# Weights of an expert split two tiles ahead of its first, halves in successive tiles, and its loads issued in two parts

**Profiler page.** How to read it: one execution, slowest core, us unless ns; L and a number is a source line. 1 busy time by engine, 2 the same in 40 slices (tenths; PEclk the granted TensorE clock), 3 DMA queues, 4 the chain that set the end, 5 groups by cost and what they waited for, 6 DMA issues and landing times.

```text
span 915.8 us, 15415 instructions
## 1 busy us (share of the span) xinstructions
PE 784.3 (86%) x3592; PEld 570.2 (62%) x3594; DVE 576.6 (63%) x1154; ACT 372.2 (41%) x641; POOL 306.4 (33%) x234
## 2 busy tenths in 40 slices
PE   3799999989985889888999986989999989999800
PEld 1677888878652434464877765767677767777700
DVE  3745553268686526676676666667776776767448
ACT  3432232221243441104556555556565656555400
POOL 1000000015745100001465553555655555556400
PEclk9899999999997899899999998999999999999965
DMA  9607300050115112101588887788898888877588
GB/s 343 257 1 267 79 1 1 0 207 1 47 47 186 56 46 58 46 25 58 95 233 214 202 242 228 190 219 184 227 239 182 225 237 193 219 175 171 94 248 324
DMA packets 55115, 138.88 MB, mean 152 GB/s; under 512 B 7536, under 2 KB 7664, under 8 KB 54576
## 3 DMA queue, kind: packets, MB, share of 16 engines
q1 hardware_dynamic: 37088, 94.99, 28.7%
q0 software_dynamic: 18000, 43.54, 25.6%
HBM read 99.72 MB, written 38.80 MB: 151 GB/s over the span
## 4 chain that ended last, share of the span: by engine, by line
PE 61%; DVE 14%; DMA 12%; issue 4%; ACT 3%; POOL 2%; DVEq 1%; SPq 1%; ACTq 0%; POOLq 0%
PE ps L732 14%; PE ps L734 13%; PE ps L733 13%; PE ps L747 6%; DMA w_big<-in_down_dram 5%; DMA work<-h_rows,stage 4%; PE ps L910 3%; PE ps L875 3%; PE ps L976 2%; PE ps L759 2%; PE ps L727 2%; DMA expert_sums<-scratch,stage 1%; DVE w_big L1389 1%; DMA w_big<-in_wmod_dram 1%; DVE w_qh L1473 1%
## 5 line engine op out<-in xcount | busy, mean ns | idle before, releaser
L479 POOL DMA_INDIRECT expert_sums<-scratch,stage x80 | 163.2, 2040 | 147.2 <-ACT scratch L689 136.9
L732 PE MATMUL ps<-hi_ring,xgT_hi 128*128 x320 | 137.0, 428 | 8.9 <-DVE w_big L1389 6.8
L459 POOL DMA_INDIRECT work<-h_rows,stage x81 | 81.2, 1003 | 148.6 <-DVE stage L1352 72.7
L734 PE MATMUL ps<-hi_ring,xgT_lo 128*128 x320 | 126.7, 396 | 0.0
L733 PE MATMUL ps<-w_big,xgT_hi 128*128 x320 | 126.3, 395 | 0.0
L1389 DVE TENSOR_TENSOR w_big<-w_big,hi_ring (+1 forms) x64 | 112.2, 1758 | 4.8 <-issue 4.8
L649 ACT ACTIVATE hi_ring<-w_big (+1 forms) x64 | 94.6, 1482 | 28.4 <-SPq L355 20.8
L693 ACT ACTIVATE work<-work 128x256 f32<-128x256 f32 x80 | 33.3, 416 | 122.7 <-DVE work L1427 122.7
L419 POOL TENSOR_TENSOR xs<-xs,scratch 128x512 f32<-128x512 f32 x12 | 15.7, 1314 | 198.4 <-DVEq L1241 198.4
L732 PEld LDWEIGHTS ps<-hi_ring,xgT_hi 128*128 128x128 f32 x320 | 60.7, 190 | 31.0 <-issue 21.5
L732 PE MATMUL ps<-hi_ring,actT_hi 128*128 x160 | 66.9, 418 | 4.5 <-DVE actT_lo L1435 2.8
(11 more groups left out here) (221 smaller groups left out, 1511.7 us busy)
## 6 DMA issues: line engine op xcount, KB each, us to landing
w_big<-in_gate_dram SPq DMA_DIRECT2D x32, 512.0 KB, 5.6
w_big<-in_up_dram SPq DMA_DIRECT2D x32, 512.0 KB, 6.7
w_big<-in_down_dram SPq DMA_DIRECT2D x32, 512.0 KB, 8.5
expert_sums<-scratch SPq DMA_DIRECT2D x1, 4352.0 KB, 17.1
xs<-in_x_dram SPq DMA_DIRECT2D x4, 1024.0 KB, 10.4
h_rows<-work SPq DMA_DIRECT2D x4, 1024.0 KB, 4.2
expert_sums<-scratch SPq DMA_DIRECT2D x16, 256.0 KB, 2.0
w_qh<-expert_sums SPq DMA_DIRECT2D x8, 512.0 KB, 9.9
```

The costliest lines, as they stand in the source:

```text
L459: pool.indirect_dma_start(out=xg[:, par, :], out_offset=None, in_=h2_dram, in_offset=bass.IndirectOffsetOnAxis(ap=stage[:, par, 0:1], axis ...
L479: pool.indirect_dma_start(out=acc_dram[par], out_offset=bass.IndirectOffsetOnAxis(ap=stage[:, par, 1:2], axis=0), in_=ye[:, par, :], in_of ...
L732: pe.matmul(out, hi, w_hi, start=first, stop=False)
L734: return pe.matmul(out, lo, w_hi, start=False, stop=last)
```

**Timings so far.**

- median of 3 runs: 922.42 us
- profiled execution: 917.57 us, span 915.8 us
- PE busy: 784.3 us (86%)
- DVE busy: 576.6 us (63%)
- ACT busy: 372.2 us (41%)
- POOL busy: 306.4 us (33%)
- expert stage: about 430 to 870 us of the span

**Task.**

```python
def body(acc, xs):
    wg, wu, wd, p = xs            # gate [256,512], up [256,512], down [512,256], one expert
    g = jnp.clip(flat @ wg.T, -7.0, 7.0)
    u = jnp.clip(flat @ wu.T, -7.0, 7.0)
    return acc + p[:, None] * (silu(g) * u @ wd.T), None
out, _ = jax.lax.scan(body, jnp.zeros_like(flat), (gate_w, up_w, down_w, probs.T))
```

**Change tried.** The table now marks the tile two ahead of an expert's first tile (`BEGIN`), whatever the experts in between. ScalarE splits the first half in that step and the second half in the step after it, both ahead of its silu; VectorE's step is as it was. `arrived` counts gate with up, and down, as two. SyncE issues gate and up of expert e when the last tile of expert e - 4 has passed its first product (`gu_done`), down when that tile is done, and notes the landings of expert e - 1 between the two.

```diff
--- before.py
+++ after.py
@@ -170,6 +170,7 @@
         hi_ring = over("hi_ring", "w_qh", EW, [P, RING * EW])
 
         AHEAD = 2
+        BEGIN = 2
         SPLIT = [(0, EW // 2), (EW // 2, EW // 2)]
         sg_w = w_flat[:, 0:C * I].rearrange("p (c i) -> p c i", c=C)
         su_w = w_flat[:, C * I:2 * C * I].rearrange("p (c i) -> p c i", c=C)
@@ -229,7 +230,7 @@
         gathered = [sem(f"gathered{n}") for n in range(2)]
         stored = [sem(f"stored{n}") for n in range(2)]
         zeros_ready, zeros_stored = sem("zeros_ready"), sem("zeros_stored")
-        landed = [sem(f"landed{n}") for n in range(RING)]
+        in_landed, down_landed = ([sem(f"{n}_landed{s}") for s in range(RING)] for n in ("in", "down"))
         arrived, hi_ready, w_ready = sem("arrived"), sem("hi_ready"), sem("w_ready")
         xt_done, x_hi, xgT_ready = sem("xt_done"), sem("x_hi"), sem("xgT_ready")
         gu_done, guc_ready, sil_ready, act_ready = sem("gu_done"), sem("guc_ready"), sem("sil_ready"), sem("act_ready")
@@ -321,11 +322,14 @@
             for b in range(B):
                 sp.dma_start(modrow[:, b, :, :], mod_dram[:, b, :].partition_broadcast(P)).then_inc(modrow_loaded, 16)
 
-            def load_expert(e, s):
-                g, u, d = expert(s * EW)
-                sp.dma_start(g, gate[bass.ds(e, 1)].rearrange("e p c i -> p (e c) i")).then_inc(landed[s], 16)
-                sp.dma_start(u, up[bass.ds(e, 1)].rearrange("e p c i -> p (e c) i")).then_inc(landed[s], 16)
-                sp.dma_start(d, down[bass.ds(e, 1)].rearrange("e p c i -> p (e c) i")).then_inc(landed[s], 16)
+            def load_in(e, s):
+                g, u, _ = expert(s * EW)
+                sp.dma_start(g, gate[bass.ds(e, 1)].rearrange("e p c i -> p (e c) i")).then_inc(in_landed[s], 16)
+                sp.dma_start(u, up[bass.ds(e, 1)].rearrange("e p c i -> p (e c) i")).then_inc(in_landed[s], 16)
+
+            def load_down(e, s):
+                _, _, d = expert(s * EW)
+                sp.dma_start(d, down[bass.ds(e, 1)].rearrange("e p c i -> p (e c) i")).then_inc(down_landed[s], 16)
 
 
             sp.wait_ge(prod_done, number["q", NG - 1, GT - 1] + 1)
@@ -333,30 +337,40 @@
             sp.dma_start(su_w, sup).then_inc(shared_loaded, 16)
             sp.dma_start(sd_w, sdown).then_inc(shared_loaded, 16)
             for e in range(RING // 2):
-                load_expert(e, e)
+                load_in(e, e)
+                load_down(e, e)
 
             h2_v = h2_dram[:, 0:D].rearrange("(t p) d -> p t d", p=P)
             for g in range(NG):
                 if g == NG - 1:
                     sp.wait_ge(prod_done, number["wo", NT - 1] + 1)
                     for e in range(RING // 2, RING):
-                        load_expert(e, e)
+                        load_in(e, e)
+                        load_down(e, e)
                 sp.wait_ge(h2_ready, GT * (g + 1))
                 sp.dma_start(h2_v[:, GT * g:GT * (g + 1), :], xn).then_inc(h2_stored, 16)
 
 
-            def ring_step(i, s, load):
+            def note_arrival(i, s):
+                sp.wait_ge(in_landed[s], i * 32 + 32)
+                sp.sem_inc(arrived, 1)
+                sp.wait_ge(down_landed[s], i * 16 + 16)
+                sp.sem_inc(arrived, 1)
+
+            def ring_step(i, s, noted):
+
                 e = i * RING + s
-                if load:
-                    done = sp.value_load(tend_i[0:1, bass.ds(e - RING, 1)], min_val=1, max_val=MAXT)
-                    sp.wait_ge(y_done, done)
-                    load_expert(e, s)
-                sp.wait_ge(landed[s], (i + 1) * 48)
-                sp.sem_inc(arrived, 1)
+                done = sp.value_load(tend_i[0:1, bass.ds(e - RING, 1)], min_val=1, max_val=MAXT)
+                sp.wait_ge(gu_done, done)
+                load_in(e, s)
+                if noted is not None:
+                    note_arrival(noted, (s - 1) % RING)
+                sp.wait_ge(y_done, done)
+                load_down(e, s)
 
             sp.dma_start(acc_dram[0][TOK:TOK + P, :], xs[:, 0, :]).then_inc(sums_begun[0], 16)
             for s in range(RING):
-                ring_step(0, s, False)
+                note_arrival(0, s)
             acc_v = [a[0:TOK, :].rearrange("(t p) d -> p t d", p=P) for a in acc_dram]
             for t in range(NT):
                 if t == GT:
@@ -365,9 +379,12 @@
                 sp.wait_ge(sy_read, t + 1)
                 sp.dma_start(acc_v[0][:, t, :], srow[:, t % 2, :]).then_inc(sums_begun[t % 2], 16)
             sp.wait_ge(tables_ready, 1)
-            with sp.Fori(1, NE // RING) as i:
+            for s in range(RING):
+                ring_step(1, s, 1 if s else None)
+            with sp.Fori(2, NE // RING) as i:
                 for s in range(RING):
-                    ring_step(i, s, True)
+                    ring_step(i, s, i if s else i - 1)
+            note_arrival(NE // RING - 1, RING - 1)
 
 
             sp.wait_ge(all_stored, 1)
@@ -664,7 +681,7 @@
                     sc.wait_ge(probs_stored, 16)
                     sc.wait_ge(prod_done, number["SG", NG - 1, 2 * IC - 1] + 1)
                     for e in range(AHEAD):
-                        sc.wait_ge(arrived, e + 1)
+                        sc.wait_ge(arrived, 2 * e + 2)
                         for at, n in SPLIT:
                             split_hi(e, e * EW, at, n)
                 if kind == "out" and g < NG - 1:
@@ -692,27 +709,32 @@
                 sc.wait_ge(guc_ready, t + 1)
                 sc.activation(guc[:, par, 0:I], guc[:, par, 0:I], ACT.Silu).then_inc(sil_ready, 1)
 
-            def step(t, i, par, start):
+            def split_at(t):
+                return sc.value_load(etab[0:1, 1, bass.ds(t, 1)], min_val=0, max_val=NE - 1)
+
+            def step(t, i, par, start, before):
 
                 if start >= 1:
                     act_high(t - 1, 1 - par, first=(start < 3))
                 x_high(t + 1, 1 - par, first=(start == 0))
-                e = sc.value_load(etab[0:1, 1, bass.ds(t, 1)], min_val=0, max_val=NE - 1)
-                base = (e & (RING - 1)) * EW
-                with sc.If(e != 0):
-                    sc.wait_ge(arrived, e + 1)
-                    split_hi(e, base, *SPLIT[0])
+                e = split_at(t)
+                for begun, part_ in ((before, 1), (e, 0)):
+                    if begun is not None:
+                        with sc.If(begun != 0):
+                            sc.wait_ge(arrived, begun * 2 + (part_ + 1))
+                            split_hi(begun, (begun & (RING - 1)) * EW, *SPLIT[part_])
                 silu(t, par)
                 if start >= 1:
                     evac_y(t - 1, i - 1 + par, (t - 1) & 3, 1 - par, first=(start < 3))
-                with sc.If(e != 0):
-                    split_hi(e, base, *SPLIT[1])
-
+                return e
+
+            begun = None
             for t in range(4):
-                step(t, t // 2, t % 2, t)
+                begun = step(t, t // 2, t % 2, t, begun)
             with sc.Fori(2, pairs) as i:
+                begun = split_at(i * 2 - 1)
                 for par in range(2):
-                    step(i * 2 + par, i, par, 4)
+                    begun = step(i * 2 + par, i, par, 4, begun)
             act_high(pairs * 2 - 1, 1)
             evac_y(pairs * 2 - 1, pairs - 1, (pairs * 2 - 1) & 3, 1)
 
@@ -1357,17 +1379,15 @@
                 tables = rt[0:1, 1].rearrange("p t e -> p (t e)")
                 ex, needs, nxt = (tables[:, n * P:n * P + MAXT] for n in range(3))
                 ve.wait_ge(ended_row, 1)
-                link(ve.tensor_copy(needs, ps[0:1, 5, 0:MAXT]), ve.memset(etab[:, :, :], 0), ve.memset(nxt[:, 0:1], 1.0))
+                link(ve.tensor_copy(needs, ps[0:1, 5, 0:MAXT]), ve.memset(etab[:, :, :], 0))
                 link(ve.tensor_scalar(ex, needs, float(NE - 1), None, ALU.min))
 
                 link(ve.tensor_tensor(nxt[:, 1:], ex[:, 1:], ex[:, 0:MAXT - 1], ALU.is_gt),
-                     ve.tensor_scalar(needs, ex, float(AHEAD), None, ALU.add), ve.tensor_copy(tend_i[:, 0:NE], cnt[0:1, 1, :]),
-                     ve.tensor_copy(etab[:, 0, 0:MAXT], ex))
-                link(ve.tensor_tensor(nxt, nxt, needs, ALU.mult))
-                link(ve.tensor_scalar(needs, nxt, float(NE), None, ALU.is_lt),
+                     ve.scalar_tensor_tensor(out=needs, in0=ex, scalar=float(AHEAD), in1=ex, op0=ALU.is_ge, op1=ALU.mult),
+                     ve.tensor_copy(tend_i[:, 0:NE], cnt[0:1, 1, :]), ve.tensor_copy(etab[:, 0, 0:MAXT], ex))
+                link(ve.tensor_tensor(etab[:, 1, 0:MAXT - BEGIN], nxt[:, BEGIN:], needs[:, BEGIN:], ALU.mult),
                      ve.tensor_scalar(tend_i[:, NE:NE + 1], tend_i[:, NE - 1:NE], 1, None, ALU.add))
-                link(ve.tensor_tensor(etab[:, 1, 0:MAXT], nxt, needs, ALU.mult),
-                     ve.tensor_single_scalar(tend_i[:, NE:NE + 1], tend_i[:, NE:NE + 1], 1, ALU.arith_shift_right))
```

(1 more changed line is left out.)

**After the run.** Run time went up by 10.5%.

The changed kernel takes 1018.01 us (median of 4 runs, 1016.55 to 1025.74) against 923.36 us of the kernel before (now the median of 4 runs): a ratio of 1.1052, 95% interval 1.101 to 1.1094. It is 95 us slower. The forecast was slower too, but 975 us with 1000 as its upper bound.

What follows compares the result with a forecast made beforehand. The prediction took TensorE to bound the expert stage. From 922.4 us it took 12 off for loads and added 66 for pauses: 976, or 985 with the clock; absorbed small waits made it 975 us, range 952 to 1000.

Steps and rivals of the forecast that it cites:

- The direction and the place: Expert stage: slower, chance 0.90; TensorE stands at each of 30 new experts while VectorE's subtraction follows clip and gated product.
- at least one further tile of slack: Old table: an expert's split began at the first tile of the expert two before, leaving its second half this slack.
- the one stall of 6.8 us: TensorE's wait for VectorE's weight split in the expert stage, put down to a late load; the change was to remove it.
- The pause: TensorE at each new expert, waiting for the second half of the split: about 2.2 us, 30 times, 66 us.
- One link of its chain: VectorE's last step ahead of a new expert: clip waits for that step's first product, ending at 566.0; clip runs from 566.00.
- Its 0.40: From TensorE wanting the new weights at 567.17 to the earliest start of VectorE's split at 567.57.
- The clock: TensorE after pauses: slower matmuls cost about 1.5 us after every fifth new pause, some 9 us; the share was an estimate.
- The gain: Roomier loads remove TensorE's 6.8 us stall, the slower matmuls after it and part of 9.1 us small waits: 12 us.
- The sum: Whole kernel: 922.4 - 12 + 66 = 976 us, or 985 with the clock, taken as 975.
- small waits that the pauses would absorb: TensorE's small waits in the same tiles, partly absorbed by the new pause; the reason for taking 975 us.

**Why the prediction was right in its cause and short in its size.**

**Main cause.** The change made the second half of a new expert's weights ready only after the gated product of the last tile ahead of it, while TensorE waited for both halves ahead of any matmul of that tile. TensorE stood 93.4 us for VectorE's subtraction, in 30 pauses, where it had stood 6.8 us. With the split begun one tile earlier and all else of the change kept, the kernel took 899.7 us and that wait was gone; with TensorE's wait made two, one for each half, it took 905.9 us and the wait was 19.4 us. The loads are free of blame: the new split with the loads of before took 1020.3 us. The Trainium skill (Perfetto Trace Analysis, Optimization Strategy) says that one gap repeated on the engine that should be saturated can mean too little SBUF or PSUM for the next tile. Here such a gap of 3.1 us repeats 30 times, and room was not what lacked: with the same ring of four experts it vanished when the split began earlier.

**The direction and the place: right.** The prediction read from VectorE's step that the subtraction stands behind clip and gated product, that TensorE has only the second product to do meanwhile, and that 30 experts are concerned. All three came out. It also said that the old table left at least one further tile of slack at every expert. At one expert it did not: behind two experts of one tile each, the old table too begins the split two tiles ahead, and there stood the one stall of 6.8 us. The prediction put all of it down to a late load. With the loads in two parts on the old table, 3.50 us of it stayed, a pause of the size that the change then made at every new expert.

**The pause: 2.2 us predicted, 3.1 us measured (93.4 / 30).** This term was mis-sized; 30 times the difference is 27 us. One link of its chain failed: the clip was to wait only for the first product of its tile. In 28 of the 30 steps the clip had no wait for TensorE ahead of it; VectorE itself came late, since the change puts the first half's subtraction at the end of the step before. At one new expert it ran until 516.72, `actT_lo` followed with no idle time, VectorE was idle another 0.30 us, and the clip began at 518.39, 1.04 us after the first product's end at 517.35. The parts of that pause are: 1.01 us from the end of the second product to the subtraction's start, 1.76 us of subtraction, 0.44 us until TensorE goes on, 3.21 us in all. The prediction had 0.40, 1.73 and about 0.07, read in a step with no subtraction just ahead of it. Its 0.40 counts from the start of TensorE's next matmul, 567.17; from the end of the second product, 566.94 + 0.39, it is 0.24.

In one step of the changed kernel VectorE had no such backlog, and ScalarE had only one copy to make. VectorE's clip, gated product and subtraction, then TensorE:

```profile
585.07 0.69 DVE L1447 TENSOR_SCALAR work<-ps 128x512 f32<-128x512 f32 x1 [0.36 <-PE ps L756]
586.25 0.43 DVE L1451 TENSOR_TENSOR work<-work 128x256 f32<-128x256 f32 x1 [0.48 <-ACT work L710]
586.65 1.76 DVE L1409 TENSOR_TENSOR w_big<-w_big,hi_ring  x1
588.89 0.49 PE L754 MATMUL ps<-hi_ring,xgT_hi 128*128 x1 [2.58 <-DVE w_big L1409]
```

The clip waited for TensorE there, and the pause was 2.58 us. In 8 steps with the backlog but without idle time behind `actT_lo` it was 2.64 to 2.69 us; in 19 steps with both (0.29 to 0.78 us of idle time) it was 3.01 to 3.44 us. What that idle time of VectorE is was not tried; the kernel before has it too. The other two pauses, 3.48 and 4.08 us, are those at which ScalarE made two copies in one step.

And a restart is not free: where one subtraction stood ahead, TensorE's first matmul came 0.43 to 0.48 us after its end. With TensorE's wait in two, it came 0.14 to 0.15 us after it. The cause of that difference was not tried.

**The clock: 9 us predicted, 27 us measured.** The prediction took it that a fifth of the pauses would let the clock fall, at 1.5 us each. The granted clock in the stage went from 0.99 to 0.91 and the same matmuls took 439.6 us in place of 412.8. Of the 30 pauses, 9 were followed by a first matmul of 0.79 us, and 13 more were followed within 3 us by a row of matmuls of about 0.63 us: 22 of 30, not 6. If all 26.7 us are put down to these 22, each cost about 1.2 us, so the price was not far off and the share was wrong. That the pauses are the cause shows in the run with two waits: no wait for the split over 0.97 us, a clock of 1.00, and matmuls of 399.1 us. The Trainium skill (TensorE: Matmul & The Clock Gate, HAM oscillation) describes the like, a kernel that waits for a transfer at each tile of its loop and pays for the return to the full clock every time; this trace agrees in part, as 22 of its 30 pauses led to it.

**The gain: 12 us predicted for the loads, none measured under the late split.** It was put at the stall of 6.8 us, its slow matmuls and part of the small waits. The loads alone, on the old split, brought 19.0 us (903.2 us against 922.2): ScalarE's waits for arrivals fell from 20.8 to 0.6 us, and TensorE's waits by 14.0 us. But the change with whole loads took 1020.3 us, with loads in two parts 1018.0, a difference within their spread. With whole loads TensorE's small waits fell as far (0.0, 2.1 and 1.7 us for gathered rows, second product and gated product): it was the late split, with its pauses, that took them away.

**The sum.** Against the 28.5 us of before, TensorE waited 93.4 us for the split and 5.2 us for all else: 93.4 - 23.3 = 70 us more. Longer matmuls are 27 us more, and 97 of the 99 us by which the span grew are named. The prediction had 66 us of pauses, 9 of clock, 12 of gain, which is 985 us, and took 10 more off for small waits that the pauses would absorb. Those 22 us taken off answer to the measured 23.3, though not for the reason given for the 12. What is missing is 27 us of pauses and 18 us of clock: with them the forecast of 53 us more would have been 98.

**A guess that the runs turned round.** After the result, ScalarE's new order was a suspect. With its copy of the second half alone put back behind the eviction, the kernel was slower still, 1049.4 us with 112.7 us of waiting for the split, as a copy at the end of a step delays the step in which VectorE must come to the last subtraction.

**What to carry to other kernels.**

When work is moved nearer to its use, write down what the preparing engine does in the last step, in program order, and which of its items depends on the consumer itself. Here the subtraction stood behind a clip that needs the consumer's own last product, so it came too late at every one of 30 experts, by 2.58 us even in the best step; one step of distance turned 1018 us into 900. Look for a place where the old schedule, by chance of the data, already does what the change will do everywhere: here one stall of the kernel before showed the pause. Let the consumer wait only for the part that it reads next: a wait moved behind six matmuls and the transposes took 1018 us to 906. And price a repeated pause with its restart, with the backlog that the change itself brings, and with the clock.

**What the runs showed that was not expected.**

TensorE's clock fell after some pauses of 2.7 to 4 us and not after others of like length: a pause of 2.69 us was followed by a matmul of 0.79 us at 502.58, while one of 2.64 us at 489.56 was followed by 0.50 us and one of 3.22 us at 950.69 by 0.49 us. What tells them apart was not tried. With waits for the split of 0.21 to 0.97 us at 29 new experts the granted clock was 1.00, higher than the 0.99 of the kernel before with fewer but longer pauses (one of 6.76 us), and the matmuls of the stage took 399.1 us against 412.8.
